# Cosine attention: denominators by ones-matmuls in the output's layout, division when the output bank is emptied

### Which function is being tuned?

```python
def _L1_attn_ref(x, w_qkv, w_out, b_out, logit_scale):      # x here is the layer norm of (1, 2048, 128)
    qkv = x @ w_qkv
    q, k, v = jnp.split(qkv, 3, axis=-1)                      # 16 heads of 64 each
    ...
    qn = q / jnp.maximum(jnp.linalg.norm(q, axis=-1, keepdims=True), EPS)
    kn = k / jnp.maximum(jnp.linalg.norm(k, axis=-1, keepdims=True), EPS)
    scale = jnp.exp(jnp.minimum(logit_scale, MAX_LOG_SCALE))
    cos_dots = jnp.einsum('bhid,bhjd->bhij', qn, kn) * scale
    attn = jax.nn.softmax(cos_dots, axis=-1)
    out = jnp.einsum('bhij,bhjd->bhid', attn, v)
    out = out.transpose(0, 2, 1, 3).reshape(b, n, -1)
    return out @ w_out + b_out                                # the caller adds x: x + this
```

### What was edited?

The sums over keys are taken with the weights being a 128x64 matrix of ones and `acc` moving (two matmuls of 512 columns per block), so that each sum arrives repeated over the 64 partitions of its head, in the layout of `psO`. VectorE inverts these 128x512 values in four pieces of 128 columns (slots 2 and 3) and divides when it empties `psO` (slot 4), which ScalarE did by a plain copy before. The projection then multiplies all 128 rows (both heads) in one matmul per tile of 128 tokens (slot 5), into the bank of the denominators, and VectorE adds that bank to `x` in one operation of 512 columns.

```diff
...
         most = sb("most", [P, 1])
         shift = sb("shift", [P, 1])
         minus_half = sb("minus_half", [P, TPC * 4])
-        ones = sb("ones", [P, 2])
+        ones = sb("ones", [P, DH])
         qk = sb("qk", [P, NT, 4, DH])
         qkn = sb("qkn", [P, TPC, 4, DH])
         q_twice = sb("q_twice", [P, TPC, 2, 2, DH], F16)
@@ -919,7 +919,7 @@
         prob = sb("prob", [P, HELD, 2, CH])
         w = sb("w", [P, NPAIR * W3])
         acc = sb("acc", [P, 2, 2, CH])
-        rden = sb("rden", [P, 2, 2, TPC])
+        rden = sb("rden", [P, CH])
         on = sb("on", [P, CH])
         (w_in, step, ready, qkv, qk_in, v_in, squared, reduced, summed, rooted, normed, split_hi, split_lo, turned, t_in,
          hi_in, lo_in, scores, probs, pv, added, den, rec_in, o_out, y_full, y_added) = (sem(n) for n in (
@@ -1124,7 +1124,7 @@
             n, c, kt, K = where(G)
             pe.wait_ge(probs, G + 1)
             if kt == 0:
-                wait(pe, y_added, 2 * (K - 1))
+                wait(pe, o_out, K - 1)
             for j in range(2):
                 last = nc.tensor.matmul(psO[c % 2][j * DH:(j + 1) * DH, :], v[n % 2][:, kt, j * DH:(j + 1) * DH],
                                         prob[:, G % HELD, j, :], start=(kt == 0), stop=(kt == KT - 1))
@@ -1132,28 +1132,20 @@
 
         def denominators(pe, K):
             pe.wait_ge(added, (K + 1) * KT)
-            wait(pe, y_added, 2 * K)
+            wait(pe, y_added, K)
             for j in range(2):
-                for i in range(TPC):
-                    x = 2 * (j * TPC + i)
-                    last = nc.tensor.matmul(psD[:, x:x + 2], acc[:, K % 2, j, i * P:(i + 1) * P], ones[:, :], start=True, stop=True)
+                last = nc.tensor.matmul(psD[j * DH:(j + 1) * DH, :], ones[:, :], acc[:, K % 2, j, :], start=True, stop=True)
             last.then_inc(den, 1)
-
-        def y_banks(K):
-            return M.ps[:, 4 + K % 2:6 + K % 2, :]
 
         def project(pe, K):
             n = K // NC
             pe.wait_ge(o_out, K + 1)
-            pe.wait_ge(rec_in, K + 1)
             for i in range(TPC):
-                for j in range(2):
-                    rows = slice(j * DH, (j + 1) * DH)
-                    last = nc.tensor.matmul(y_banks(K)[:, j, i * P:(i + 1) * P], on[rows, i * P:(i + 1) * P],
-                                            wo[rows, n * P:(n + 1) * P], start=True, stop=True)
+                last = nc.tensor.matmul(psD[:, i * P:(i + 1) * P], on[:, i * P:(i + 1) * P], wo[:, n * P:(n + 1) * P],
+                                        start=True, stop=True)
             last.then_inc(y_full, 1)
 
-        DEN_AT, PROJ_AT = 2, 4
+        DEN_AT, INVERT_AT, DIVIDE_AT, PROJ_AT = 1, (2, 3), 4, 5
 
         def attend_pe(pe):
             for G in range(0, STEPS, 2):
@@ -1186,19 +1178,11 @@
             nc.scalar.activation(prob[:, G % HELD, :, :], psS[G % 2], ACT.Exp, bias=shift[:, 0:1],
                                  scale=1.0 / (K_UP * Q_UP)).then_inc(probs, 1)
 
-        def copy_out(act, K):
-            act.wait_ge(pv, (K + 1) * KT)
-            wait(act, y_full, K)
-            nc.scalar.activation(on[:, :], psO[K % 2], ACT.Copy).then_inc(o_out, 1)
-
         def attend_act(act):
             for G in range(0, STEPS, 2):
                 n, D = G // NSTEP, G % NSTEP // 2
                 exps(act, G)
                 exps(act, G + 1)
-                K = where(G)[3] - 1
-                if K >= 0 and D % DPC == 0:
-                    copy_out(act, K)
                 if G in EARLY_TURN:
                     for kind in range(3):
                         move(act, 0, EARLY_TURN[G], kind, early_bank(EARLY_TURN[G], kind))
@@ -1208,24 +1192,26 @@
                     high_part(SPLIT_W[G])
                 if n + 1 < NPAIR:
                     make_act(act, n + 1, D)
-            copy_out(act, NPAIR * NC - 1)
-
-        def invert(dve, K):
+
+        def invert(dve, K, i):
+            ks = slice(i * P, (i + 1) * P)
             dve.wait_ge(den, K + 1)
-            nc.vector.reciprocal(rden[:, K % 2, :, :].rearrange("p j i -> p (j i)"), psD[:, 0:4 * TPC:2]).then_inc(rec_in, 1)
-
-        def weigh(dve, K):
+            wait(dve, o_out, K)
+            nc.vector.reciprocal(rden[:, ks], psD[:, ks]).then_inc(rec_in, 1)
+
+        def divide(dve, K):
+            dve.wait_ge(rec_in, (K + 1) * TPC)
+            dve.wait_ge(pv, (K + 1) * KT)
+            wait(dve, y_full, K)
+            nc.vector.tensor_tensor(on[:, :], psO[K % 2], rden[:, :], ALU.mult).then_inc(o_out, 1)
+
+        def add_up(dve, K):
             dve.wait_ge(y_full, K + 1)
-            dve.wait_ge(rec_in, K + 1)
             if K == 0:
                 dve.wait_ge(ready, 2)
-            for j in range(2):
-                wait(dve, y_added, 2 * K + j)
-                for i in range(TPC):
-                    xs = M.X[:, K % NC * TPC + i, :]
-                    last = nc.vector.scalar_tensor_tensor(out=xs, in0=y_banks(K)[:, j, i * P:(i + 1) * P],
-                                                          scalar=rden[:, K % 2, j, i:i + 1], in1=xs, op0=ALU.mult, op1=ALU.add)
-                last.then_inc(y_added, 1)
+            wait(dve, y_added, K)
+            xs = M.X[:, K % NC * TPC:(K % NC + 1) * TPC, :].rearrange("p t c -> p (t c)")
+            nc.vector.tensor_tensor(xs, xs, psD, ALU.add).then_inc(y_added, 1)
 
         def accumulate(dve, G):
             n, c, kt, K = where(G)
@@ -1252,12 +1238,17 @@
                 if n + 1 < NPAIR:
                     make_dve(dve, n + 1, D)
                 K = where(G)[3] - 1
-                if K >= 0 and D % DPC == DEN_AT:
-                    invert(dve, K)
+                if K >= 0 and D % DPC in INVERT_AT:
+                    for i in range(TPC // 2):
+                        invert(dve, K, INVERT_AT.index(D % DPC) * (TPC // 2) + i)
+                if K >= 0 and D % DPC == DIVIDE_AT:
+                    divide(dve, K)
                 if K >= 0 and D % DPC == PROJ_AT:
-                    weigh(dve, K)
-            invert(dve, NPAIR * NC - 1)
-            weigh(dve, NPAIR * NC - 1)
+                    add_up(dve, K)
+            for i in range(TPC):
+                invert(dve, NPAIR * NC - 1, i)
+            divide(dve, NPAIR * NC - 1)
+            add_up(dve, NPAIR * NC - 1)
 
         loads = ((w[:, :], "ca_w"), (factor[:, :], "ca_ls"), (bo[:, :], "ca_bo"), (wo[:, :], "ca_wo"))
         norm(loads=[(dst, args[src]) for dst, src in loads], loaded=w_in)
```

### What did one profiled run look like?

How to read it: one execution, slowest core, us unless ns; L and a number is a source line. 1 busy time by engine, 2 the same in 40 slices (tenths; PEclk the granted TensorE clock), 3 DMA queues, 4 the chain that set the end, 5 groups by cost and what they waited for, 6 DMA issues and landing times. The chain is left out here.

```text
span 2195.1 us, 35568 instructions
## 1 busy us (share of the span) xinstructions
PE 1929.5 (88%) x13775; PEld 809.6 (37%) x13775; DVE 1558.8 (71%) x2761; ACT 1204.1 (55%) x1652; POOL 336.3 (15%) x211
## 2 busy tenths in 40 slices
PE   5996455999999999999999999996999889986897
PEld 2665342333333333333333333333222222224565
DVE  5565976777676767767777777766787898873666
ACT  2232115776676766667766676543345677763222
POOL 2000003331312212222122121003300000000210
PEclk8565777999999999999999999997566899985999
DMA  1000000000000000000000000001000000000000
GB/s 51 2 2 12 0 21 20 1 1 1 1 1 1 1 1 1 1 1 1 1 1 1 1 1 1 1 1 53 1 1 1 1 1 1 1 1 12 19 22 26
DMA packets 11005, 14.76 MB, mean 7 GB/s; under 512 B 2016, under 2 KB 8928, under 8 KB 10336
## 3 DMA queue, kind: packets, MB, share of 16 engines
q1 hardware_dynamic: 10848, 12.61, 1.8%
HBM read 11.56 MB, written 1.05 MB: 6 GB/s over the span
## 5 line engine op out<-in xcount | busy, mean ns | idle before, releaser
L1239 DVE TENSOR_TENSOR ca_acc<-ca_acc,ca_prob 128x1024 f32<-128x1024 f32 x480 | 633.5, 1320 | 90.0 <-ACT ca_prob L1186 56.6
L1186 ACT ACTIVATE ca_prob<-ps,ca_shift 128x1024 f32<-128x1024 f32 x512 | 542.0, 1110 | 154.4 <-PE ps L1119 153.7
L1129 PE MATMUL ps<-ca_prob,ca_v 128*64 128x512 f32 x2048 | 503.4, 613 | 0.0
L1771 ACT ACTIVATE gq_prob<-ps 128x1024 f32<-128x1024 f32 (+3 forms) x320 | 272.2, 896 | 157.4 <-PE ps L1742 84.9
L1111 PE MATMUL ps<-ca_qhh,ca_kT 128*128 128x512 f16 x1024 | 274.3, 387 | 36.7 <-ACT ca_prob L1186 32.2
L1675 DVE TENSOR_REDUCE gq_part<-ps 128x1 f32<-128x512 f32 x384 | 241.0, 683 | 48.2 <-PE ps L1620 46.5
L1620 PE MATMUL ps<-gq_k,gq_qall 32*128 32x512 f16 (+3 forms) x640 | 201.9, 415 | 32.6 <-DVE gq_part L1675 21.1
L1129 PEld LDWEIGHTS ps<-ca_prob,ca_v 128*64 128x64 f32 x2048 | 126.1, 138 | 263.8 <-issue 258.4
L1065 POOL TENSOR_TENSOR ca_rnorm<-ca_norm,ca_minus_half 128x16 f32<-128x16 f32 x32 | 115.2, 3599 | 573.8 <-DVE ca_norm L1037 573.8
L1762 PE MATMUL ps<-gq_prob,gq_v 128*32 128x512 f32 (+3 forms) x1280 | 187.4, 665 | 0.3 <-ACT gq_o L1777 0.2
L1119 PE MATMUL ps<-ca_qlo,ca_kT 64*128 64x512 f16 x1024 | 159.8, 391 | 0.0
(11 more groups left out here) (275 smaller groups left out, 2456.6 us busy)
## 6 DMA issues: line engine op xcount, KB each, us to landing
mx_wgu<-in_mx_wgu SPq DMA_DIRECT2D x8, 256.0 KB, 2.6
ca_w<-in_ca_w SPq DMA_DIRECT2D x1, 1536.0 KB, 5.9
la_masks<-in_la_masks SPq DMA_DIRECT2D x1, 1040.0 KB, 5.1
x<-in_x SPq DMA_DIRECT2D x4, 256.0 KB, 3.5
gq_cos<-in_gq_cos SPq DMA_DIRECT2D x1, 1024.0 KB, 5.2
gq_sin<-in_gq_sin SPq DMA_DIRECT2D x1, 1024.0 KB, 7.0
mx_wd<-in_mx_wd SPq DMA_DIRECT2D x8, 128.0 KB, 2.5
out<-x SPq DMA_DIRECT2D x4, 256.0 KB, 2.3
```

What stands on the lines that cost most here:

```text
L1129: last = nc.tensor.matmul(psO[c % 2][j * DH:(j + 1) * DH, :], v[n % 2][:, kt, j * DH:(j + 1) * DH], prob[:, G % HELD, j, :], start=(kt == ...
L1186: nc.scalar.activation(prob[:, G % HELD, :, :], psS[G % 2], ACT.Exp, bias=shift[:, 0:1], scale=1.0 / (K_UP * Q_UP)).then_inc(probs, 1)
L1239: nc.vector.tensor_tensor(a, a, prob[:, G % HELD, :, :], ALU.add).then_inc(added, 1)
L1771: nc.scalar.activation(prob[:, S % HELD, :, a:CH], psS[S % 2][:, :, a:CH], ACT.Exp, scale=SC).then_inc(probs, 1)
```

### What were the times without the change?

| | before |
|---|---|
| time, median of 3 runs | 2202.39 us (2196.37 to 2211.92) |
| the profiled execution's own time | 2196.95 us |
| its span | 2195.1 us |
| granted TensorE clock, mean of the span | 0.869 |
| PE busy | 1929.5 us (88%) |
| DVE busy | 1558.8 us (71%) |
| ACT busy | 1204.1 us (55%) |
| POOL busy | 336.3 us (15%) |

### Faster or slower?

Run time went down by 2.7%.

| | before | after |
|---|---|---|
| time, median | 2201.23 us (4 runs, 2196.37 to 2211.92) | 2144.26 us (4 runs, 2140.33 to 2148.21) |
| ratio to before, 95% interval | | 0.9733 [0.9699, 0.9767] |
| the profiled execution's own time | 2196.95 us | 2144.70 us |
| span | 2195.1 us | 2142.6 us |

The account below looks back on a forecast made before the run. The prediction took TensorE to set the pace in the changed stage, with VectorE staying ahead. From 2202 us it took 35 us of TensorE work and added 2 us for a longer end: 2169 us, range 2152 to 2192.

Parts of the forecast that it names:

- The step that failed: Changed stage: TensorE, busy 99.58 of 100 us, sets the pace, so time taken from it comes off the end.
- VectorE's waits: Inside a block, VectorE's waits for TensorE vanish with the later slots; no time was given for this.
- The term for TensorE's work: Per block, denominators save about 0.95 us and the projection some 0.15 us; 32 x 1.1 = 35 us less.
- The end after the last block: The unoverlapped end after the last block gets some 2 us longer.
- A reciprocal of 128 columns: On VectorE, 128 columns take about 0.95 us, four pieces 3.8 us per block.
- its busy time: VectorE gets about 2.6 us more per block, 83 us in all, near 85 to 90% of the stage.
- The rival: Reciprocals make VectorE late; TensorE waits about 1.5 us per block, 48 us back, ending near 2215 us.
- the copy that ScalarE lost: ScalarE loses a copy of 0.6 us per block, worth little.

### Why was the prediction wrong?

It had the direction and, nearly, the durations of all new instructions, and missed the size: 33 us forecast, 57 us measured in the whole time, 50.8 us in the profiled stage (from its first score matmul to its last addition to `x`).

- **Main cause.** Most of the stage's gain came from where the closing work of a block stands among the other work, not from less of it. With the old instructions left as they were, and only the projection with its addition to `x` moved from slot 4 to 5 and the old sums with their reciprocal from slot 2 to 1, the stage took 1079.3 us instead of 1117.0: 37.7 of the 50.8 us. TensorE ran the same 6076 records in both: it stood for 22.8 us instead of 43.8, and it was busy for 1056.5 us instead of 1073.1, with no stretch at half clock left from the second pair on. The whole times agree in direction and give a smaller share: that kernel took 0.9855 [0.9769, 0.9940] of before, the full change 0.9733 [0.9699, 0.9767], so about half of the gain, with a wide interval. The new instructions with everything left in the old places were not run, so the shares hold for this order of the two steps.
- **The step that failed** was the first: TensorE sets the pace (99.58 of 100 us busy), so what is taken from TensorE comes off the end. That stretch of 100 us happened to hold no stall; in the next one TensorE was busy for 94.60 us. Six times, once per pair of heads, it stood 3.4 to 4.4 us. At one of these places, VectorE waited 1.94 us for the projection and added for 2.29 us ahead of a sum for which GpSimd, then ScalarE, then TensorE were waiting. The prediction named VectorE's waits, said that they would vanish, and gave them no price. They did not vanish: VectorE's idle time in front of the addition went from 87.7 to 60.2 us, but the sum no longer stands behind it. With projection and addition moved behind the sum, the old stage became 19.7 us shorter. With the addition put ahead of the sum in VectorE's order in the changed kernel, and nothing else, its stage became 19.5 us longer and TensorE's wait of 4.3 us returned.
- **The clock** was not in the sum at all. From the second pair on, the old stage had 11 stretches at 1.2 GHz, 41 us together: six behind the long waits, five behind the two-column sums followed by a short wait for ScalarE. In the changed stage there are two of 3.4 us. If TensorE is the busy engine, a stretch at half clock loses half its length, an estimate of 41 / 2 = 20 us before and 7 / 2 = 3 us after; the busy time of the same 6076 records fell by 16.6 us when all 11 were gone. The Trainium skill, page "TensorE: Matmul & The Clock Gate", section "HAM oscillation — how this bites in real kernels", describes a matmul kernel that waits for a DMA between bursts of matmuls and finds its clock at half after each of these waits. The trace agrees for the first of the two places, where the wait is for ScalarE: after 4.38 us of it the granted clock was 0.55.
- **The term for TensorE's work was nearly right as work and wrong as time.** Forecast were 35 us less; the rows give 0.94 us per block, 30 us. But doing the new ones-matmuls twice, which gives 27.5 us back to TensorE, made the stage only 7.5 us longer (the whole time 15.3 us), and the stage with old instructions in the new slots was only 13.1 us longer than the changed one (1079.3 - 1066.2). Between these two stages, TensorE is busy for 28.4 us less (1056.5 and 1028.1) and stands for 15.3 us more (22.8 and 38.1). In most pairs it waits 0.80 + 0.40 + 0.40 + 1.74 + 0.40 = 3.7 us for ScalarE in the changed kernel, against 0.34 + 0.40 + 0.40 = 1.1 us with old instructions in the new slots. In the last pair, where no next pair is prepared, the saving is kept: from the same score matmul to the end of the stage 141.3 us against 146.2. The end after the last block, forecast to grow by 2 us, did not: from the last multiplication by the values to the last addition it took 9.0 us before and after.
- **VectorE** was sized well. A reciprocal of 128 columns took 922 ns (forecast 0.95 us), dividing 683 ns and adding 688 ns (0.65 us each); its busy time rose by 88 us (1558.8 to 1647.1; forecast 83). The rival, in which the reciprocals stop TensorE by 1.5 us per block and lose 48 us, did not come true: TensorE stands for less of the changed stage (38.1 us) than of the old one (43.8 us). Whether the reciprocals have a part in the waits of 3.7 us per pair, no run shows.
- **What stays open.** When the two-column sums bring the half clock. Followed by a wait of 0.33 us they had it behind them in four of six pairs of the kernel before, and in six of six with projection and addition alone moved. With the sums one slot earlier the wait stayed (0.34 us) and the clock did not fall, and with the sums back in the changed kernel and no such wait it did not fall either. The 13.1 us between the old instructions in the new slots and the change are not divided either: the shorter TensorE work and the copy that ScalarE lost (0.6 us per block) were not tried apart. Also open is what the whole time adds to the stage. The stages around it run the same instructions, and in the profiled executions they took 1078.1 us before and 1076.4 after, with 1110.5 in the run with projection and addition alone moved, at a clock of 0.77 behind the stage. That run's whole time was 1.0004 [0.9961, 1.0046] of before although its stage was 19.7 us shorter. All six other kernels lie further above the changed one in whole time than in the stage, by 6 to 31 us (57.0 us against 50.8 for the kernel before, 15.3 against 7.5 with the ones-matmuls done twice), and the stretch behind the stage was shortest in the changed kernel (701.4 us; 711.3 us and more in the others).

### What carries over to other kernels?

Read "engine X is busy for 99% of a stretch" over a whole period of the work before a saving is counted in full; here one stretch of 100 us was free of stalls and the next was not. When an operation waits on an engine that runs in program order, look at what stands behind it in that order and who is waiting for that: here VectorE's wait for the projection held up TensorE by 4.4 us by way of the sum behind it, and once the sum was ahead, VectorE still waited 1.99 us while TensorE stood for 0.40 us. Before new arithmetic is credited with a gain, try the old arithmetic in the new places; here two constants gave three quarters of the stage's gain (37.7 of 50.8 us), and by the whole times about half.

### What did the runs show of the hardware?

- A clock that falls for a short time is a price of its own: there were 3.4 us at 1.2 GHz behind a wait of 4.4 us, so that the same four matmuls took 1.04 us instead of 0.61, and 6.8 us behind a wait of 4.27 us with the addition put ahead of the sum in the changed kernel. Matmuls with two moving columns for 1.95 us, followed by a wait of 0.33 us, had such a stretch behind them in four of six pairs of the kernel before and not in the other two.
- The stages that were not touched took 701 to 738 us behind the changed one, with a granted clock of 0.84 to 0.77 and the same instructions. A change of 20 us inside one stage can be hidden by that in the whole time.
